# Score chunks and transposes of the probabilities in pairs on TensorE, in a cross-attention and expert kernel

## The diff under test

Group 0 of the transposes moves behind score chunk 1, and group 2 behind score chunk 3. The attention group of tile t-2 stays behind chunk 0. No other engine's program changes.

before: S0, A, P0, S1, P1, S2, P2, S3, P3, attend ...

after: S0, A, S1, P0, P1, S2, S3, P2, P3, attend ...

```diff
@@ -1018,13 +1018,18 @@
 
             def step(at):
                 t, b, r = at.t, at.batch, at.quarter
-                for c in range(NC):
+                if tile_ok(t):
+                    score_chunk(at, 0)
+                if tile_ok(t - 2):
+                    attn_turn(at)
+                for c in (0, 2):
                     if tile_ok(t):
-                        score_chunk(at, c)
-                    if c == 0 and tile_ok(t - 2):
-                        attn_turn(at)
+                        if c == 2:
+                            score_chunk(at, 2)
+                        score_chunk(at, c + 1)
                     if tile_ok(t - 1):
                         probs_turn(at, c)
+                        probs_turn(at, c + 1)
                 if batch_ok(b + 1) and r == 1:
                     xn_turn(at, 0)
                 if tile_ok(t - 1):
```

## The computation

```python
def xattn(queries, keys, values, mask, ...):      # queries: (16, 512, 256), keys and values: (16, 1601, 256)
    Q = queries @ Wq + bq
    K = keys @ Wk + bk
    V = values @ Wv + bv
    scores = jnp.einsum('bik,bjk->bij', Q, K) / SCALE
    scores = jnp.where(mask == 0, -jnp.inf, scores)
    probs = jax.nn.softmax(scores, axis=-1)
    context = jnp.einsum('bij,bjk->bik', probs, V)
    return layernorm(context) * ln_gamma + ln_beta
...
x = x + xattn(_layernorm(x), ctx_1024, ctx_1024, mask, ...)
x = x + ffn(_layernorm(x), ...)                   # top-1 routing, capacity 1024, two products per expert
```

## The kernel as it stood

| what | value |
| --- | --- |
| median of 3 runs (lowest, highest) | 1343.47 us (1342.74, 1346.29) |
| profiled execution: time, span | 1344.38 us, 1342.6 us |
| TensorE busy | 1249.1 us, 93% |
| VectorE busy | 987.4 us, 74% |
| ScalarE busy | 756.0 us, 56% |
| GpSimd busy | 562.6 us, 42% |
| granted clock of TensorE, mean | 0.975 of full speed |
| score matmul, hi by hi (512 of them), mean | 388 ns |
| score matmul, the two other kinds (512 each), mean | 346 ns |

### One profiled run, no edit

How to read it: one execution, slowest core, us unless ns; L and a number is a source line. 1 busy time by engine, 2 the same in 40 slices (tenths; PEclk the granted TensorE clock), 3 DMA queues, 4 the chain that set the end, 5 groups by cost and what they waited for, 6 DMA issues and landing times. The chain is left out here.

```text
span 1342.6 us, 23704 instructions
## 1 busy us (share of the span) xinstructions
PE 1249.1 (93%) x8625; PEld 1158.0 (86%) x8625; DVE 987.4 (74%) x2360; ACT 756.0 (56%) x1415; POOL 562.6 (42%) x548
## 2 busy tenths in 40 slices
PE   4899999999999999999999999994699999999996
PEld 3899898898998989989989899993599899998996
DVE  3667887877878778787777877774477777687774
ACT  4776667766667676676766667661143343333331
POOL 2343445443454434544344443544043364254342
PEclk7999999999999999999999999996799999999998
DMA  5866625445354453443634535330322331231200
GB/s 189 273 217 215 216 91 202 147 150 195 103 191 156 137 196 129 164 175 118 211 131 147 184 101 204 106 110 19 131 76 73 112 99 61 89 120 59 84 29 13
DMA packets 96964, 181.93 MB, mean 136 GB/s; under 512 B 8880, under 2 KB 76822, under 8 KB 96720
## 3 DMA queue, kind: packets, MB, share of 16 engines
q1 hardware_dynamic: 90704, 166.31, 37.1%
q0 software_dynamic: 6144, 14.09, 2.8%
HBM read 149.38 MB, written 33.82 MB: 136 GB/s over the span
## 5 line engine op out<-in xcount | busy, mean ns | idle before, releaser
L916 PE MATMUL outp<-ctx_hi,probsT_hi 128*128 128x256 f32 (+1 forms) x832 | 245.2, 295 | 0.0
L918 PE MATMUL outp<-ctx_hi,probsT_lo 128*128 128x256 f32 (+1 forms) x832 | 233.6, 281 | 0.0
L917 PE MATMUL outp<-ctx_lo,probsT_hi 128*128 128x256 f32 (+1 forms) x832 | 233.1, 280 | 0.0
L1237 ACT ACTIVATE hid_hi<-hid 128x512 fp32r<-128x512 f32 x128 | 80.9, 632 | 242.0 <-DVE hid L1285 242.0
L916 PE MATMUL scores<-ctxT_hi,qkT_hi 128*128 128x402 f32 x512 | 198.7, 388 | 3.6 <-DVE rowmax L776 2.0
L668 DVE TENSOR_TENSOR probsT_lo<-turn,probsT_hi 128x512 fp32r<-128x512 f32 (+1 forms) x256 | 149.9, 586 | 55.4 <-ACT probsT_hi L517 53.7
L918 PE MATMUL scores<-ctxT_hi,qkT_lo 128*128 128x402 f32 x512 | 177.3, 346 | 0.0
L917 PE MATMUL scores<-ctxT_lo,qkT_hi 128*128 128x402 f32 x512 | 177.3, 346 | 0.0
L517 ACT ACTIVATE probsT_hi<-turn 128x512 fp32r<-128x512 f32 (+1 forms) x256 | 131.5, 514 | 78.3 <-PE turn L970 69.5
L916 PEld LDWEIGHTS outp<-ctx_hi,probsT_hi 128*128 128x128 f32 (+1 forms) x832 | 157.1, 189 | 2.8
L1285 DVE TENSOR_SCALAR hid<-hps,b_t 128x512 f32<-128x512 f32 x128 | 95.7, 748 | 85.7 <-PE hps L1326 85.4
(11 more groups left out here) (160 smaller groups left out, 3258.5 us busy)
## 6 DMA issues: line engine op xcount, KB each, us to landing
mask_in<-in_mask_BxSxS_ik SPq DMA_DIRECT2D x64, 800.5 KB, 4.5
ctxT_lo_raw<-in_ctx_1024T SPq DMA_DIRECT2D x32, 804.0 KB, 7.3
room<-in_L_ffn_w SPq DMA_DIRECT2D x16, 1024.0 KB, 5.6
ctx_lo_raw<-in_ctx SPq DMA_DIRECT2D x16, 640.0 KB, 7.1
slots<-blank SPq DMA_DIRECT2D x8, 1040.0 KB, 10.1
rows<-slots SPq DMA_DIRECT2D x16, 520.0 KB, 3.4
room<-in_x SPq DMA_DIRECT2D x16, 512.0 KB, 9.2
ctx_lo_raw<-in_ctx SPq DMA_DIRECT2D x16, 512.0 KB
```

Of the source, the lines that this page charges most:

```text
L916: mm(out, w_hi, m_hi, start=first, stop=False)
L917: mm(out, w_hi, m_lo, start=False, stop=False)
L918: return mm(out, w_lo, m_hi, start=False, stop=last)
```

## Timing with the edit

New time over old: 1.0546, so slower.

The changed kernel takes 1418.04 us (1415.43 to 1421.57, 4 runs) against 1344.88 us: 5.5% slower, ratio 1.0546, interval 1.052 to 1.0573, or 73 us more. The profiled execution has a span of 1419.5 us against 1342.6.

What follows compares the result with a forecast made beforehand. The prediction took TensorE as nearly always busy, waiting only on buffers and data from ScalarE and VectorE. A loss of 4.0 minus 0.3 us in each of 15 batches gave +55, cut to +48: 1391 us, range 1362 to 1406.

Steps and rivals of the forecast that it cites:

- no slack for a late group in any quarter: TensorE in all four quarters of a batch: a group 2 about 1.0 us later delays it by about 1.0 us each.
- the earlier scores buy nothing: Score chunks: the scores are ready earlier, but the max reduction starts only after the mask and the late groups; no gain.
- The waits in quarters 1 and 2: TensorE's waits for group 2's bank and low part, and for the query product's low part: about +1.0 us each.
- for quarters 3 and 0 it named ScalarE: After quarters 3 and 0, ScalarE is solid from exponential to attention output copy, for which TensorE already waits: +1.0 us each.
- The delay in a quarter: Group 2 behind chunk 3: it and the work queued behind it come about 1.0 us later against the tile's start.
- A saving of 0.3 us in a batch: TensorE: one switch fewer from transposes to products per tile, worth some 0.08 us; 0.3 us taken off per batch.
- The sum of 55 us: Whole kernel: 4.0 minus 0.3 us in a batch, by 15 batches, given as an upper estimate of the loss.
- idle time of ScalarE should absorb some of the delay: ScalarE: its idle time should take up part of the delay, so +48 us was taken instead of +55.
- led the delay through ScalarE: Group 2's eviction, mask's second half (0.95 us), group 3's eviction and low part, max reduction, exponential: about 1.0 us late.

Runs made afterwards that it cites:

- the first pair alone: Kernel before, with only group 0 of the transposes moved behind score chunk 1 and group 2 left in place: 1349.11 us, ratio 1.004.

## Looking back

### Why the direction was right and the size was not

**The main cause.** TensorE now makes the last quarter of a tile's scores (chunk 3) before the third of the four groups of transposes of the previous tile's probabilities (group 2), not after it. So group 2 reaches ScalarE and VectorE 1.1 us later, and all that they have queued behind it moves by as much, up to a result that TensorE waits for; that happens in all four quarters of a batch (a quarter is one tile). With group 2 moved alone and group 0, the first of the four, left where it was, the kernel took 1418.5 us, the whole of the loss (1344.9 before, 1418.0 with both moved); with group 0 moved alone, 1349.1 us. Fifteen batches of four quarters at 1.1 us are 66 us, and TensorE's clock, falling after the longer waits, adds the rest, some 6 us.

**What held.** The forecast said that TensorE has no slack for a late group in any quarter, and that the earlier scores buy nothing. Both are shown. The waits in quarters 1 and 2 were named (for the bank of group 2, and for the low part of the next batch's query product) and grew from 0.3 to 1.4 and from 0.2 to 1.3 us. For quarters 3 and 0 it named ScalarE, solid from the exponential to the copy of the attention output; in quarter 0 that stretch, up to TensorE's transposes of the copy, is 4.8 us in both kernels, and it starts 1.1 us later in the tile. With group 2 put back in quarter 1 alone, the kernel took 1399.5 us and that quarter fell from 14.7 to 13.7 us, the others staying: the delays add up and don't overlap.

**Where the size failed: four terms of the sum, all to the same side.** The forecast was 48 us more, the measurement 73.

- The delay in a quarter was put at 1.0 us; it is 1.1. Over 60 quarters that is 6 us.
- A saving of 0.3 us in a batch, 5 us in all, was taken off for one switch fewer from transposes to products in each tile. It can't be taken off once more: a chunk behind transposes holds TensorE for 1.19 us, behind another chunk for 1.11, and this 1.11 is already the delay. In TensorE's own work the saving was given back by longer rows of transposes: from the transposes of the attention output to the first product of probabilities and context (`attend`) it needs 4.87 us before (512.22 to 517.09) and 4.86 after (495.03 to 499.89).
- The sum of 55 us was cut to 48 because idle time of ScalarE should absorb some of the delay. No row of the trace stood behind this step, and nothing was absorbed: each quarter grew by the full 1.1 us. ScalarE's idle time lies in front of the groups of transposes, where it grew from 70 to 156 us, and in front of the exponential, where it stayed at 82 us; a late input makes the first longer and leaves the second as it is. The engine in the chain has slack only if it has something else to do while it waits, and its order was fixed.
- TensorE's clock was left out. The kernel before shows no stretch below full clock between 60 and 900 us; the changed one shows several of about 4 to 7 us at half the clock, after waits of 1.3 to 2.0 us. With the waits in quarters 0 and 2 filled with unused products the stretches were gone and the time fell by 6 us, to 1411.8.

These are 6, 5, 7 and 6 us, 24 of the 25 that were missed. The range ended at 1406 us: the first three terms alone would have moved the forecast to 1409.

The Trainium skill tells of such a fall of the clock in another kernel, in "TensorE: Matmul & The Clock Gate", under "A second HAM failure mode: psum-queue depth-cycling": frequent short idle times between groups of matmuls made the clock swing between its two levels. The trace agrees: no wait of TensorE between 200 and 716 us is over 1.8 us, and its clock falls all the same. The Trainium skill's "Perfetto Trace Analysis", under "Optimization Strategy", says to find the gaps of the limiting engine and make the dependencies behind them start sooner; here that reading, done for one quarter at a time, gives the loss.

**A mechanism that was right in part.** Up to the reduction of the scores to the row maximum, the forecast led the delay through ScalarE: eviction of group 2, second half of the mask, eviction of group 3, reduction. If that were the only way, making both halves of the mask ahead of the late group would give back most of it; it gave 11 us, from 1418 to 1407. VectorE's own order stands beside it as a branch of nearly the same length: the low part of group 2 (0.69 us), small operations, and in quarter 0 three statistics of 0.41 us. With the mask and these statistics both made ahead of the late group, quarter 0 fell from 15.3 to 14.3 us, near its 14.2 of before, and the kernel took 1388.9 us. In quarter 0 the wait of TensorE that grew was also not the one named: it was the wait for the normalised tile out of VectorE (0.7 to 1.8 us), which comes earlier in the step, while the wait for ScalarE's copy of the attention output stayed at 0.6 us and only ended later.

**What stays open.** In quarters 2 and 3 some 0.8 us remain with the mask made early. The code lets the reduction overwrite `probs`, which the late groups still read, so it can't be pulled ahead of them without a second buffer; that was not tried. Why the clock falls behind the waits of quarters 0 and 2 in some batches and not in others, and never behind the 1.4 us of quarter 1, is open. With those two filled, the waits left in quarters 1 and 3 brought no stretch at the lower clock between 60 and 900 us of the profiled execution. Nor was the cause of the cost of the first pair alone, 6 us, followed beyond the 4 us of longer rows.

### What to carry to other kernels

When work on the busiest engine is reordered, ask what the other engines have queued behind the piece that gets later, and follow both of them, since relieving one of two branches of nearly equal length gives little (here 0 to 0.3 us of 0.95). An in-order engine's idle time absorbs a late input only if other work stands ahead of the wait; idle time in front of the wait is not slack. Where the busiest engine already waits a little once per stage, price a delay at its full length per stage, and add something for its clock if the waits grow.

### What the runs showed of the hardware that was not expected

- Waits of 1.3 to 2.0 us on TensorE, once in about 15 us, were enough to bring its granted clock to 0.5 for stretches of mostly about 4 us, but only in some batches (seven stretches in one profiled execution). With the waits of quarters 0 and 2 filled with products into unused columns the clock stayed at 1.00, though a wait of 1.4 us was left in every batch. Such a stretch cost 0.7 to 2.5 us of a batch's time.
- Eight fp32 transposes of 128 x 128 in a row took 0.79 to 0.81 us from first start to the start of what followed, where no wait fell among them; groups of four behind a score chunk took 0.35 us each. The first score product after transposes cost 0.08 us more than the others, but dropping one such switch per tile saved nothing in the sum.
